# Moebius rounds of a graph kernel: products of up to eight tiles in one VectorE instruction and one sum over both, in place of one multiply-and-sum per tile

**Profiler page.** One profiled execution on the slowest core, in us unless ns is written; L12 is line 12 of the kernel. 1 busy time (PEld: TensorE's weight loads), 2 busy tenths in 40 slices (PEclk: granted clock), 3 DMA queues, 4 the chain that ended last, 5 costly groups with the idle time before them and its releaser, 6 DMA issues. The chain is left out here.

```text
span 6692.0 us, 87139 instructions
## 1 busy us (share of the span) xinstructions
PE 2855.2 (43%) x14090; PEld 2140.7 (32%) x14090; DVE 3827.1 (57%) x13954; ACT 1759.2 (26%) x5935; POOL 4683.3 (70%) x4806
## 2 busy tenths in 40 slices
PE   6899999567777650000000046666667200000000
PEld 5778999355545440000000023333335100000000
DVE  4444444665654463766677847777777614434566
ACT  1111001311111010333333357777774000000002
POOL 5777777477777766777777367777774377777763
PEclk8776555787888775555555568887878655555555
DMA  4333333876666622222222053333332322222220
GB/s 112 99 103 100 99 102 97 242 223 195 192 197 194 193 71 58 55 55 55 55 55 53 16 139 103 101 100 101 101 100 61 103 72 56 56 55 56 56 50 20
DMA packets 436176, 660.69 MB, mean 99 GB/s; under 512 B 161588, under 2 KB 273110, under 8 KB 435620
## 3 DMA queue, kind: packets, MB, share of 16 engines
q0 software_dynamic: 184864, 440.99, 25.8%
q10 hardware_dynamic: 127152, 159.92, 7.5%
q1 hardware_dynamic: 123860, 56.46, 3.5%
HBM read 556.31 MB, written 100.68 MB: 98 GB/s over the span
## 5 line engine op out<-in xcount | busy, mean ns | idle before, releaser
L818 POOL DMA_INDIRECT s_rows<-y_split,srcS x880 | 863.4, 981 | 349.2 <-issue 246.1
L1747 POOL DMA_INDIRECT eq_frow<-fx_tab,srcS x880 | 895.4, 1018 | 280.7 <-issue 267.9
L1344 POOL DMA_INDIRECT mb_rows<-x_tab,mb_idx x882 | 832.7, 944 | 343.3 <-issue 260.0
L500 POOL DMA_INDIRECT s_rows<-in_x,srcS x880 | 853.9, 970 | 296.3 <-issue 268.4
L2036 POOL DMA_INDIRECT gt_rows<-h_tab,gt_idx x882 | 834.0, 946 | 291.0 <-issue 264.6
L1769 ACT ACTIVATE eq_pb<-eq_wrow 128x64 f32<-128x64 f32 (+1 forms) x3520 | 864.0, 333 | 334.1 <-DVE eq_msg L1848 281.2
L1793 PE MATMUL eq_ps<-eq_msg,eq_onehot 128*128 128x320 f32 x1760 | 735.6, 578 | 477.2 <-DVE eq_onehot L204 419.2
L1793 PEld LDWEIGHTS eq_ps<-eq_msg,eq_onehot 128*128 128x128 f32 x1760 | 424.1, 253 | 788.2 <-DVE eq_acc L1856 566.1
L1000 DVE TENSOR_TENSOR s_agg<-s_agg,s_ps 128x256 f32 x880 | 370.1, 421 | 449.7 <-PE s_ps L894 320.9
L894 PE MATMUL s_ps<-s_onehot,s_rows 128*128 128x128 bf16 x5280 | 479.8, 248 | 311.8 <-DMA s_rows<-y_split,srcS 272.1
L1453 PE MATMUL mb_ps<-ident,mb_rows 128*128 128x128 f32 x49 | 15.3, 364 | 1383.1 <-ACT mb_rows L1420 1381.9
(11 more groups left out here) (437 smaller groups left out, 6042.5 us busy)
## 6 DMA issues: line engine op xcount, KB each, us to landing
eq_wrow<-w_tab ACTq DMA_DIRECT2D x223, 264.0 KB
w_tab<-s_wrow ACTq DMA_DIRECT2D x220, 264.0 KB, 2.2
s_es<-in_side ACTq DMA_DIRECT2D x220, 136.0 KB
mb_rows<-x_tab,mb_idx POOLq DMA_INDIRECT x882, 2.5
gt_rows<-h_tab,gt_idx POOLq DMA_INDIRECT x882, 2.5
s_rows<-in_x,srcS POOLq DMA_INDIRECT x880
s_rows<-y_split,srcS POOLq DMA_INDIRECT x880
eq_frow<-fx_tab,srcS POOLq DMA_INDIRECT x880, 2.9
```

Of the source, the lines that this page charges most:

```text
L500: pool.indirect_dma_start(rows[:, n % SLOTS, :], None, a["x"], bass.IndirectOffsetOnAxis(ap=s["srcS"][:, n:n + 1], axis=0)).then_inc(gathe ...
L818: pool.indirect_dma_start(rows[:, n % SLOTS, :], None, t["ys"], bass.IndirectOffsetOnAxis(ap=s["srcS"][:, n:n + 1], axis=0)).then_inc(gath ...
L1344: pool.indirect_dma_start(rows[:, r, n, :], None, t["x1"], bass.IndirectOffsetOnAxis(ap=idx[:, r, n:n + 1], axis=0)).then_inc(gathered[r][ ...
L1747: pool.indirect_dma_start(frow[:, n % SLOTS, :], None, features, bass.IndirectOffsetOnAxis(ap=s["srcS"][:, n:n + 1], axis=0)).then_inc(gat ...
```

**Timings so far.**

| | before |
|---|---|
| time, median of three | 6690.68 us |
| the profiled execution | 6693.76 us, span 6692.0 us |
| POOL (GpSimd) busy, whole span | 4683.3 us, 70% |
| DVE (VectorE) busy, whole span | 3827.1 us, 57% |
| ACT (ScalarE) busy, whole span | 1759.2 us, 26% |
| gathers of the Moebius turns (L1344) | 882, 832.7 us busy, mean 944 ns, first at 2608.8 us, last at 3783.6 us |
| dot products of the turns with `xd` (L1496) | 882, 207.6 us busy, mean 287 ns |

**Task.**

```python
def mobius_add(x, y):
    x2 = jnp.sum(x * x, axis=-1, keepdims=True)
    y2 = jnp.sum(y * y, axis=-1, keepdims=True)
    xy = jnp.sum(x * y, axis=-1, keepdims=True)
    num = (1.0 + 2.0 * xy + y2) * x + (1.0 - x2) * y
    den = 1.0 + 2.0 * xy + x2 * y2
    return num / jnp.maximum(den, EPS)
...
messages = mobius_add(x[src], -x[dst])

def body(out, em):
    m, idx = em
    return (out.at[idx].set(mobius_add(out[idx], m)), None)
out0 = jnp.zeros((n, d), dtype=x.dtype)
total, _ = jax.lax.scan(body, out0, (messages, dst))
count = jnp.zeros((n,), dtype=x.dtype).at[dst].add(1.0)
scale = 1.0 / jnp.maximum(count, 1.0)
aggr = mobius_scalar_mul(scale[:, None], total)
return mobius_add(x, aggr)
...
x = _layernorm(x + _L0_gnn_ref(...))
x = _layernorm(x + _L1_gnn_ref(x, edge_index), axis=-1)     # n = 6250, d = 128
x = _layernorm(x + _L2_gnn_ref(...))
x = _layernorm(x + _L3_gnn_ref(...))
```

**Modification.** The chunks of the Moebius turns grow from at most four tiles to at most eight (EIGHTS: 10 chunks for 49 tiles where there were 15), each over two PSUM banks; the rings of `copied` and `scaled` become two chunks deep instead of four, so the same eight banks are in use. The two dot products of a tile were one multiply-and-sum instruction each (and each leaves a read of the accumulator behind it). Now a chunk gets one product instruction with `xd`, one with `fold`, and one sum over the last axis of both products. The sum of a chunk stands behind the products of the next one; the last sum of a turn stands alone. The two results lie in one tensor, `dots_q`. The small instructions, the scaling and the update of `fold`, one instruction per tile each, stay, but their signals now come per chunk of up to eight.

```diff
--- before.py
+++ after.py
@@ -64,6 +64,8 @@
 PART = tuple(slice(UPTO[g] - SIZES[g], UPTO[g]) for g in range(NG))
 CHUNKS = tuple((g, n, min(n + 4, UPTO[g])) for g in range(NG) for n in range(PART[g].start, PART[g].stop, 4))
 CHUNKS_TO = tuple(sum(1 for c in CHUNKS if c[0] <= g) for g in range(NG))
+EIGHTS = tuple((g, n, min(n + 8, UPTO[g])) for g in range(NG) for n in range(PART[g].start, PART[g].stop, 8))
+EIGHTS_TO = tuple(sum(1 for c in EIGHTS if c[0] <= g) for g in range(NG))
 WW = D + 4
 FW = 3 * D
 SILU_NORM = 1.679
@@ -1249,7 +1251,7 @@
 
 
     EPS = 1e-7
-    NC = len(CHUNKS)
+    NC = len(EIGHTS)
     with ExitStack() as ctx:
         def sb(name, shape, dt=F32):
             return ctx.enter_context(nc.sbuf_tensor(f"mb_{name}", shape, dt))
@@ -1264,12 +1266,13 @@
         cz2 = sb("cz2", [P, 2, TILES])
         n2 = sb("n2", [P, TILES])
         ps = ctx.enter_context(nc.psum_tensor("mb_ps", [P, 8, 512], F32))
-        copied = lambda c: ps[:, c % 4, 0:(CHUNKS[c][2] - CHUNKS[c][1]) * D].rearrange("p (u d) -> p u d", d=D)
-        scaled = lambda c: ps[:, 4 + c % 4, 0:(CHUNKS[c][2] - CHUNKS[c][1]) * D].rearrange("p (u d) -> p u d", d=D)
-        prod = sb("prod", [P, 2, 2, 4, D])
+        flat = ps[:].rearrange("p b f -> p (b f)")
+        wide = lambda bank, c: flat[:, 512 * bank:512 * bank + (EIGHTS[c][2] - EIGHTS[c][1]) * D].rearrange("p (u d) -> p u d", d=D)
+        copied = lambda c: wide(2 * (c % 2), c)
+        scaled = lambda c: wide(4 + 2 * (c % 2), c)
+        prod = sb("prod", [P, 2, 2, 8, D])
         junk = prod[:].rearrange("p a b w d -> p (a b w) d")
-        dots = sb("dots", [P, TILES])
-        q_ = sb("q", [P, TILES])
+        dots_q = sb("dots_q", [P, 2, TILES])
         w = [sb(f"w{n}", [P, TILES]) for n in range(9)]
         v = [sb(f"v{n}", [P, TILES]) for n in range(10)]
         bm = sb("bm", [P, 2, TILES])
@@ -1338,7 +1341,7 @@
                             pool.wait_ge(idx_ready[r], b + 1)
                             pool.sem_inc(took, 1)
                             for g in range(p + 1):
-                                pool.wait_ge(scaled_ready, b * (2 * NC) + (r * NC + CHUNKS_TO[g]))
+                                pool.wait_ge(scaled_ready, b * (2 * NC) + (r * NC + EIGHTS_TO[g]))
                                 pool.sem_inc(took, 1)
                                 for n in range(PART[g].start, PART[g].stop):
                                     pool.indirect_dma_start(rows[:, r, n, :], None, t["x1"],
@@ -1371,25 +1374,25 @@
                 for p, lo, hi in phases(turns):
                     with act.Fori(lo, hi) as b:
                         for r in range(2):
-                            for k in range(CHUNKS_TO[p]):
-                                g, lo_, hi_ = CHUNKS[k]
+                            for k in range(EIGHTS_TO[p]):
+                                g, lo_, hi_ = EIGHTS[k]
                                 if lo_ == PART[g].start:
                                     act.wait_ge(gathered[r][g], (before[g] + b + 1) * (16 * SIZES[g]))
-                                if k >= 4:
-                                    act.wait_ge(multiplied, b * (2 * NC) + (r * NC + k - 3))
+                                if k >= 2:
+                                    act.wait_ge(multiplied, b * (2 * NC) + (r * NC + k - 1))
                                 act.copy(copied(k), rows[:, r, lo_:hi_, 0:D]
-                                         ).then_inc(copied_ready, 1 if k + 1 < CHUNKS_TO[p] else 1 + NC - CHUNKS_TO[p])
+                                         ).then_inc(copied_ready, 1 if k + 1 < EIGHTS_TO[p] else 1 + NC - EIGHTS_TO[p])
                             act.copy(idx[:, r, 0:UPTO[p]],
                                      s["span_src"][:, 0:UPTO[p], bass.ds(2 * b + (2 + r), 1)].rearrange("p t o -> p (t o)")
                                      ).then_inc(idx_ready[r], 1)
                             act.wait_ge(gm_ready, 2 * b + (r + 1))
-                            for k in range(CHUNKS_TO[p]):
-                                g, lo_, hi_ = CHUNKS[k]
-                                if k >= 4:
-                                    act.wait_ge(folded, b * (2 * NC) + (r * NC + k - 3))
+                            for k in range(EIGHTS_TO[p]):
+                                g, lo_, hi_ = EIGHTS[k]
+                                if k >= 2:
+                                    act.wait_ge(folded, b * (2 * NC) + (r * NC + k - 1))
                                 for n in range(lo_, hi_):
                                     ins = act.activation(scaled(k)[:, n - lo_], rows[:, r, n, 0:D], ACT.Copy, scale=gm[:, n:n + 1])
-                                ins.then_inc(scaled_ready, 1 if k + 1 < CHUNKS_TO[p] else 1 + NC - CHUNKS_TO[p])
+                                ins.then_inc(scaled_ready, 1 if k + 1 < EIGHTS_TO[p] else 1 + NC - EIGHTS_TO[p])
                 act.sem_inc(arrived, 1)
                 act.wait_ge(go, c + 1)
                 act.sem_inc(took, 1)
@@ -1483,24 +1486,29 @@
 
             def turn(p, b, r):
                 T = UPTO[p]
-                many = CHUNKS_TO[p]
+                many = EIGHTS_TO[p]
                 dve.sem_clear(own)
                 do = Chain(dve, own)
+                upto = lambda c: b * (2 * NC) + (r * NC + (c + 1 if c + 1 < many else NC))
+
+                def sums(c):
+                    g, lo, hi = EIGHTS[c]
+                    dve.wait_ge(multiplied, upto(c))
+                    do.put(dve.tensor_reduce(dots_q[:, :, lo:hi], prod[:, c % 2, :, 0:hi - lo], AX_X, ALU.add))
+
                 for c in range(many):
-                    g, lo, hi = CHUNKS[c]
-                    dve.wait_ge(copied_ready, b * (2 * NC) + (r * NC + (c + 1 if c + 1 < many else NC)))
+                    g, lo, hi = EIGHTS[c]
+                    dve.wait_ge(copied_ready, upto(c))
                     if c >= 2:
                         do.sync()
-                    for k, other in enumerate((xd, fold)):
-                        for n in range(lo, hi):
-                            ins = dve.tensor_tensor_reduce(out=prod[:, c % 2, k, n - lo], in0=copied(c)[:, n - lo], in1=other[:, n, 0:D],
-                                                           scale=1.0, scalar=0.0, op0=ALU.mult, op1=ALU.add,
-                                                           accum_out=(dots, q_)[k][:, n:n + 1])
-                        if k == 0:
-                            do.put(ins)
-                    ins.then_inc(multiplied, 1 if c + 1 < many else 1 + NC - many)
-                dve.wait_ge(multiplied, b * (2 * NC) + (r * NC + NC))
-                dt, qq = dots[:, 0:T], q_[:, 0:T]
+                    dve.tensor_tensor(prod[:, c % 2, 0, 0:hi - lo], copied(c), xd[:, lo:hi, 0:D], ALU.mult)
+                    dve.tensor_tensor(prod[:, c % 2, 1, 0:hi - lo], copied(c), fold[:, lo:hi], ALU.mult
+                                      ).then_inc(multiplied, 1 if c + 1 < many else 1 + NC - many)
+                    if c:
+                        sums(c - 1)
+                sums(many - 1)
+                do.sync()
+                dt, qq = dots_q[:, 0, 0:T], dots_q[:, 1, 0:T]
                 t0, an, pr, den, rm, valid, al, nn, m2 = (x[:, 0:T] for x in w)
                 h1, h2, xy, aa, ww, dd, rr, ap, nb, n2b = (x[:, 0:T] for x in v)
                 b0, b1, cc0, cc1, m = bm[:, 0, 0:T], bm[:, 1, 0:T], cz[:, 0, 0:T], cz[:, 1, 0:T], n2[:, 0:T]
```

**Estimate beforehand.** GpSimd's gathers bound the wide turns, a serial VectorE chain the end. Terms of 4.4, 3.6, 3.2, about 4.5, 2 and about 1 in each of three turns, less some for ScalarE's copies, made about +18 us: 6708 us, 6699 to 6718.

**After the run.** About level: a run takes 0.27% more time than it did.

The change made the kernel slower by a little under 0.3%: 6714.02 us against 6694.29 us (medians of 12 runs each), a ratio of 1.0027 with a 95% interval of 1.0018 to 1.0036, which is 12 to 24 us. The profiled execution had a span of 6710.3 us. VectorE runs 11020 instructions instead of 13954 and is busy for 3962.5 us instead of 3827.1 us: fewer instructions, more time. (The busy time of an engine counts an instant once where instructions overlap; only the figure for a group of instructions is a plain sum over them.)

A forecast was written before the change was run, and what follows sets the result against it.

The forecast's parts named there:

- Fewer instructions, not fewer elements: VectorE dot products of the Moebius turns: 0.12 to 0.16 us more for each tile, over 100 us of busy time.
- Only the end of the stage pays, as GpSimd paces the wide turns: Moebius turns: extra VectorE time vanishes in idle time where GpSimd paces, and counts in the serial end, about +18 us.
- The other case that the prediction priced: Only turns of one to nine tiles pay: +9 us, 6700 us, no change by the bound; within 0.2% had 0.25.
- Waits for eight scaled tiles: First update of fold waits for eight scaled tiles, about 1 us in each of three turns.
- 27-tile turns: Only the last group of the 27-tile turn pays, 2 us.
- 17-tile turns, products and sums: Two turns of 17 tiles, each from 7.4 to about 10.2 us: about 4.5 us, part hidden behind gathers.
- 9-tile turns: Two turns of nine tiles in the serial end: 3.2 us more.
- 5-tile turns: Four turns of five tiles in the serial end: 3.6 us more.
- one-tile turns: Ten turns of one tile, each from 0.66 us to about 1.1, as the sum awaits its products: 4.4 us.
- ScalarE's earlier copies: Copies by ScalarE that come earlier with the wider chunks give some time back; no size of its own given.
- The rival that wide chunks and short rings are to blame: From an experiment, not the prediction: VectorE waits longer for copied and scaled tiles; stage stays at +15 us or more.

**Why the prediction was right, and where its sum was off.**

**The main cause.** The Moebius stage became 23.4 us longer, because the new form takes VectorE more time for a tile, in the narrow turns, where nothing but VectorE's own instructions, one behind the other, sets the pace. The old instruction multiplies and sums in one pass (287 ns for 128 elements, and a product alone takes 292 ns): two passes over 128 elements for a tile, starts 0.21 us apart, 0.42 us. The new form reads a tile's elements twice to multiply and its 256 products once more to sum them: two products of 1024 for eight tiles start 1.14 us apart, their sum of 2048 lasts 2.28 us, about 0.57 us for a tile before any wait between instructions. With the new form in chunks of four the stage was 19.3 us longer than before, with chunks of eight and the old multiply-and-sum 3.6 us. The whole kernel was slower by a factor of 1.0027 (1.0018 to 1.0036).

**Fewer instructions, not fewer elements: right.** The prediction was that VectorE gets slower by 0.12 to 0.16 us for each tile, as the new form passes over 512 elements where the old one passed over 256. It ran 2934 instructions fewer and was 135 us busier, 0.15 us for each of 882 tiles. Products of 1024 elements start 1.14 us apart and products of 128 start 0.20 us apart, so 896 elements cost 0.94 us, and 128 cost 0.13 us. That leaves about 0.07 us for each instruction to be saved, although one of 128 elements lasts 0.29 us: the rest of its fixed part lies under its neighbour. The Trainium skill, "VectorE: DVE Perf Modes", section on the TRN2 errata, gives an fp32 `tensor_tensor` add of N elements (N + 151) / 0.96 ns. The products with `xd` agree, 292 ns for 128 elements (291 by the formula) and 1225 ns for 1024 (1224); those with `fold` are a little shorter, 281 and 1215 ns. The same page, under the rules for kernel authors, expects `tensor_reduce` to run at 1×, one element a cycle. The trace agrees: the sum takes 2277 ns for 2048 elements and 1209 ns for 1024, 1.04 ns for each element more, as the products do.

**Only the end of the stage pays, as GpSimd paces the wide turns: right.** The prediction was that the extra time falls into idle time while GpSimd's gathers set the pace. In 200 us in the middle of the stage (turns of 49, 43 and 36 tiles) GpSimd issued 161 gathers before and after, with VectorE busy for 137 us and then for 167. With the old multiply-and-sum put back in the turns of 27 tiles and fewer only, the stage was 2.5 us longer than before, although VectorE stayed 107.6 us busier than before over the kernel. On top of the change, 41 us of extra products in the 49-tile turns added 1.8 us; 13 us of extra products in the turns of 17 tiles and fewer added 13.7 us. The other case that the prediction priced, that only the turns of one to nine tiles pay and the whole is 9 us, did not come: those turns added 11.5 us (1.2 of it a wait for scaled tiles), and the turns of 27 and 17 tiles 11.9.

**The terms of the sum.** The prediction gave 18 us in all. That is close to the 19.7 us between the medians, but their interval is 12 to 24 us, and the stage, whose growth is known better, grew by 23.4 us; that 18 came so near the time is in part luck. The time itself was forecast as 6708 us and measured as 6714.02; 3.6 us of that is the kernel before, 6690.68 us ahead of the prediction and 6694.29 us beside the change.

The terms follow. "Waits for eight scaled tiles" is the time for which the update of `fold` stands still until ScalarE has scaled a whole chunk of eight.

| part | predicted | measured in the stage |
|---|---|---|
| 27-tile turns | 2 | 4.2 |
| 17-tile turns, products and sums | about 4.5 | 5.2 |
| waits for eight scaled tiles, fold update | about 3, at three turns | 1.3 + 1.2 + 1.2 = 3.7 |
| 9-tile turns | 3.2 | 3.3 |
| 5-tile turns | 3.6 | 3.6 |
| one-tile turns | 4.4 | 3.5 |

(The 17- and 9-tile turns' measured entries leave out the update of `fold` of the turn ahead: 7.7 less 1.3 and 1.2, and 4.5 less 1.2. Of the 5.2 us, 0.36 are the one longer pause behind the last sum of the first 17-tile turn.) The predicted terms add up to 20.7 us, so some 2.7 us were taken off again, without a term, for ScalarE's earlier copies. Two terms and this deduction were mis-sized. The term for the 27-tile turns, 2 us, took the serial chain to begin at the end of the last of them; it begins with the first. VectorE's waits from 3570 us to 3620 us before the change:

```profile
DVE mb_prod L1496 <- ACT mb_ps L1380: 12.5, 3, 7.6
```

and from 3570 us to 3625 us after it:

```profile
DVE mb_fold L1560 <- ACT mb_ps L1394: 1.7, 3, 1.2
DVE mb_prod L1504 <- DVE mb_fold L1560: 1.0, 2, 0.6
```

After the change VectorE waits for no copied tile in either 27-tile turn; the 12.5 us of slack there were used up, and 4.2 us came out at their end. The other way, each one-tile turn's products and sum took 0.44 us more, just as forecast, but the turn only 0.35 us, since the wait ahead of its first product shrank from 0.85 to 0.69 us in every second turn and by 0.04 us in the others. The deduction for ScalarE's earlier copies was at most these 0.04 to 0.16 us for a turn, 0.9 us in the ten one-tile turns together, and not 2.7.

**Growth of the stage and growth of the time.** 23.4 us is 0.35%, inside the measured interval, at its upper end. The parts of the kernel behind the stage took 2894.7 us in the trace of the change and 2900.4 us before, but 2898.3 to 2899.3 us in four of the kernels of the experiments, which leave those parts alone, and 2894.5 us in a fifth; that is scatter and no gain of the change.

**What fell.** The rival that wide chunks and short rings are to blame does not hold for more than 3.6 of the 23.4 us: VectorE waits 91 us for scaled tiles with either form once chunks are eight wide, and with the old form that kernel is as fast as before (ratio 0.9999, 0.9990 to 1.0008). What stays open is 0.5 us of the 23.4, the difference to the sum of the two halves; the single pause of 0.36 us is of that size, but no run ties the two together.

**What to carry to other kernels.**

An instruction that multiplies and sums in one pass beats one wide product and one wide sum as long as its fixed cost, seen from start to start in the timeline, is less than the extra pass: here 0.07 us for a product and 0.08 us for a multiply-and-sum against 0.13 us for 128 more elements. Count passes over elements first and instructions second, and take the fixed cost from the distance between neighbouring starts, not from the duration of one. Where turns shrink, look for the turn at which the pacing engine changes, after the change and not before it: here VectorE still waited for copied tiles for 12.5 us in the 27-tile turns before the change, and for none after it.

**What the runs showed that was not expected.**

A turn can run late without any cost at the end. With 3.4 us of extra products in each 49-tile turn VectorE fell behind by up to 7.2 us more than in the changed kernel while GpSimd's gathers went on undisturbed, and narrower turns gave most of it back (from 10.0 us late at the eleventh 49-tile turn to 4.7 us at the second with 36 tiles).

A chunk's sum that the next chunk's products must wait for costs more than its own length: behind a sum of 1024 the next product starts after 1.31 us, behind a product of 1024 after 1.14 us, 0.17 us for each such place. Another sum, which has nothing to wait for, starts 1.13 us behind a sum of 1024.
